# Expert units of a two-layer recurrent kernel: weights in tiles of their own, units placed in three stretches, new step orders

### What does this kernel compute?

```python
def _L1_attn_ref(x, ...):            # 8 heads, D = 128
    def step(S, inputs):
        q_t, k_t, v_t, g_t, b_t = inputs
        S = S * jnp.exp(g_t)[..., None]
        kv = jnp.einsum('bhd,bhdv->bhv', k_t, S)
        delta = b_t[..., None] * (v_t - kv)
        S = S + k_t[..., None] * delta[:, :, None, :]
        o = jnp.einsum('bhd,bhdv->bhv', q_t, S)
        return (S, o)
def _L1_ffn_ref(x, W1, b1, W2, b2, Wg, bg):     # D_MODEL 128, D_FF 512, 4 experts
    gate_logits = jnp.einsum('bld,de->ble', x, Wg) + bg
    idx = jnp.argmax(jax.nn.softmax(gate_logits, axis=-1), axis=-1)
    h = jax.nn.gelu(jnp.einsum('bld,edf->belf', x, W1) + b1[None, :, None, :], approximate=False)
    y = jnp.einsum('belf,efd->beld', h, W2) + b2[None, :, None, :]
    return jnp.einsum('beld,ble->bld', y, jax.nn.one_hot(idx, N_EXPERTS))
xn = _layernorm(x, axis=-1)
x = x + _L1_attn_ref(xn, ...) * _silu(_L1_ffn_ref(xn, ...))
```

### Which lines change?

The expert weights get tiles of their own (e_w1, e_w2, e_wg), and the second load is dropped. Of the early units, 0 to 5 stay in the fill; 6 to 15 and the first choice move into a list FIRST for head 0's turn. The 16 late units start at the head of LAST. Hidden values, choice masks and banks move to other places, GpSimd's clearing of gmt and aqk is done whole at the start, and the Gelu table is loaded by hand in places. In the steady turns GpSimd's list is rotated: the levels up to 3a of the next head are in the turn before. The lists of ScalarE and VectorE for TURN, FIRST and LAST are left out below; they are reordered in the same way.

```diff
@@ -74,7 +74,7 @@
...
 EARLY_UNITS = EARLY_EXPERTS * F1
-NARROW_UNITS = EARLY_UNITS + 2 * F1
+NARROW_UNITS = EARLY_UNITS + 3 * F1
 def after(eng, sem, count):
@@ -129,39 +129,49 @@
 TURN = {
-    "pe": """L1a -C0d -C0s L1b -C1r +Pa -C1d Va -C1s -C2r X1 -C2d L2a -C2s -C3r +Pk G1 -C3d L2b L3a -C3s -C4r
-        -C4d -C4s L3b -C5r X2 -C5d Vb -C5s +Pq -C6r L4a -C6d G2 -C6s L4b -C7r L5a -C7d X3 Pg -Oa -Ob
-        G3 +Pv L5b X4 L6a G4 L6b -Na X5 -Nb G5 +M0 +L0a +M2 +L0b -Wa -Wb X6 Ka Kb G6 +M4""".split(),
...
-    "pool": """L1a L1b L2a L2b L3a L3b L4a L4b L5a -Oa -Ob L5b L6a L6b +L0a +L0b +J""".split(),
+    "pe": """L1a M4 -C0d -C0s L1b -C1r +Pa -C1d -C1s -C2r -C2d L2a Va -C2s X1 -C3r +Pk -C3d -C3s G1 Vb -C4r L2b
+        -C4d -C4s X2 -C5r L3a L3b -C5d -C5s +Pq -C6r L4a -C6d G2 -C6s L4b -C7r L5a -C7d X3 Pg -Oa
+        -Ob +Pv G3 L5b X4 L6a G4 L6b -Na X5 -Nb G5 +M2 +M0 +L0a -Wa -Wb +L0b X6 Ka Kb G6""".split(),
...
+    "pool": """L3b L4a L4b L5a -Oa -Ob L5b L6a L6b +L0a +L0b +J +L1a +L1b +L2a +L2b +L3a""".split(),
 }
 FILL = {
-    "pe": """Pa u0 b u1 l0 u2 Pk d0 u3 d1 u4 l1 u5 u6 d2 u7 l2 Pq d3 d4 u8 d5 u9 d6 d7 d8 u10 u11 d9 u12 Pv d10
-        u13 d11 l3 u14 d12 u15 d13 d14 d15 M0 x L0a M2 L0b M4""".split(),
-    "act": """Ba Ue b Ul v0 v1 v2 m0 Pk v3 v4 e0 m1 F v5 v6 v7 Pq v8 w0 v9 h1 Sk m2 Sq v10 Z v11 Pv w1 Q v12 v13
-        v14 m3 v15 h2 w2 w3 x""".split(),
-    "dve": """E T01 T02 T03 T11 T12 T13 Sq D Dq T21 T22 T23 s0 b x M3 M4""".split(),
-    "pool": """L0a L0b J x""".split(),
+    "pe": """b u0 Pa l0 u1 Pk u2 d0 l1 d1 u3 Pq l2 d2 u4 Pv l3 L0a d3 L0b d4 u5 x0 M0 M2 d5 M4""".split(),
+    "act": """b Ba Ue Ul g0 v0 m0 Pk v1 e0 m1 F h1 Sk Pq v2 m2 v3 Sq Z Pv v4 Q m3 w0 x0 v5""".split(),
+    "dve": """b E x0 T01 T02 T03 T11 T12 T13 D Sq Dq T21 T22 T23 M3 M4""".split(),
+    "pool": """L0a L0b J""".split(),
+}
+FIRST = {
+    "pe": """u6 L1a u7 +Pa L1b d6 L2a +Pk X1 G1 L2b u8 X2 d7 L3a u9 d8 L3b +Pq d9 u10 G2 L4a d10 u11 L4b X3 d11
+        u12 G3 d12 u13 L5a X4 d13 u14 L5b d14 u15 L6a d15 +Pv G4 X5 Va L6b Vb G5 +L0a +L0b Pg X6 Ka
+        +M0 +M2 Kb x1 G6""".split(),
...
+    "pool": """L1a L1b L2a L2b L3a L3b L4a L4b L5a L5b L6a L6b +L0a +L0b +J +L1a +L1b +L2a +L2b +L3a""".split(),
 }
 LAST = {
-    "pe": """-C0d -C0s -C1r L1a L1b -C1d -C1s -C2r -C2d X1 -C2s L2a -C3r -C3d -C3s L2b L3a -C4r G1 -C4d Va L3b
-        -C4s X2 -C5r L4a -C5d G2 -C5s L4b -C6r Vb -C6d X3 -C6s L5a z0 L5b -C7r G3 -C7d u16 Pg -Oa X4
-        -Ob G4 -Na u17 d16 -Nb u18 X5 L6a L6b u19 d17 G5 -Wa d18 u20 X6 -Wb Ka u21 Kb d19 u22 G6 d20
-        C0d d21 C0s z1 u23 C1r u24 C1d l4 C1s u25 C2r d22 C2d d23 C2s u26 C3r d24 C3d l5 C3s u27 l6
-        C4r u28 C4d d25 C4s u29 C5r u30 C5d d26 C5s d27 C6r d28 C6d u31 C6s d29 C7r l7 d30 C7d d31
-        Oa Ob Na Nb Wa Wb""".split(),
...
-    "pool": """L1a L1b L2a L2b L3a L3b L4a L4b L5a L5b -Oa -Ob L6a L6b Oa Ob""".split(),
+    "pe": """M4 u16 L1a L1b -C0d Va -C0s u17 -C1r d16 u18 -C1d Vb -C1s X1 L2a L2b -C2r d17 -C2d d18 -C2s u19 G1
+        L3a L3b -C3r X2 -C3d u20 -C3s d19 -C4r u21 -C4d G2 L4a L4b -C4s u22 -C5r L5a X3 -C5d d20
+        -C5s G3 -C6r u23 -C6d L5b X4 -C6s d21 -C7r G4 -C7d u24 Pg -Oa -Ob u25 d22 -Na -Nb X5 L6a L6b
+        G5 -Wa d23 u26 -Wb d24 X6 u27 G6 Ka d25 Kb u28 C0d d26 C0s l4 C1r d27 C1d d28 C1s u29 C2r l5
+        C2d u30 C2s u31 C3r d29 C3d C3s l6 C4r C4d C4s d30 C5r C5d C5s l7 C6r C6d C6s C7r C7d d31 Oa
+        Ob Na z0 Nb Wa z1 Wb""".split(),
...
+    "pool": """L3b L4a L4b L5a -Oa -Ob L5b L6a L6b Oa Ob""".split(),
 }
+
 def l1_attention(nc, xn, s_acc, y_out, beta, square, masks, packs, e, x1, out):
@@ -228,22 +238,34 @@
...
         e_w1, e_w2, e_wg, e_vec = e["w1"], e["w2"], e["wg"], e["vec"]
-        e_hid = [half_of(kq[:, 1, n // 2, :], n % 2) for n in range(4)]
+        e_hid = [half_of(x[:, 1, :], n) for x in (kst, vs) for n in range(2)]
         e_y = [None] + [half_of(x[:].rearrange("p c v -> p (c v)"), n) for x, n in ((st, 0), (st, 1), (dl, 0))]
...
         y1_late = sb("y1_late", [HALF])
-        w1_late, w2_late, wg_late = (at, ar), (cq, aw), sumt
-        hid_late = [half_of(x[:], n) for x in (cv, al) for n in range(2)]
+        hid_late = [half_of(x[:], n) for x in (cq, aw) for n in range(2)]
         y_late = [None, y1_late[:]] + [half_of(ks[:, 0, :], n) for n in range(2)]
...
         above_late = [x.bitcast(U32) for x in (half_of(gt[:, 0, :], 0), half_of(gt[:, 0, :], 1), half_of(kst[:, 0, :], 0))]
-        unit_late = lambda pair, n: chunk(pair[(n - EARLY_UNITS) // (2 * F1)], (n - EARLY_UNITS) % (2 * F1))
-        e_above = [half_of(x[:, 1, :], n).bitcast(U32) for x, n in ((gmt, 0), (gmt, 1), (aqk, 0))]
+        e_above = [x.bitcast(U32) for x in (half_of(gt[:, 1, :], 0), half_of(gt[:, 1, :], 1),
+                                            half_of(dl[:].rearrange("p c v -> p (c v)"), 1))]
         e_b1, e_b2, e_bg = e_vec[:, 0:E1 * F1], e_vec[:, E1 * F1:E1 * (F1 + 1)], e_vec[:, E1 * (F1 + 1):E1 * (F1 + 2)]
-        b_up, b_down, b_logit = (b_l[0], b_l[1], b_g[0]), (b_g[1], b_o[0]), b_o[1]
-        down_late, l_late = (b_x[1], b_x[1], b_g[1], b_x[1]), b_x[0]
+        b_logit, l_late = b_g[0], b_x[0]
+        def up_bank(n):
+            if n < F1:
+                return b_l[n % 2]
+            if n < EARLY_UNITS:
+                return b_o[0]
+            return b_x[0] if n < NARROW_UNITS else (b_l[0], b_l[1], b_g[0])[n % 3]
+        def down_bank(x):
+            if x < E1:
+                return b_o[1] if x else b_g[1]
+            return b_g[1] if x == 2 * E1 - 1 else b_x[1]
         counters = Counters(nc, ctx)
...
@@ -328,22 +349,20 @@
         def turns(engine, step):
-            def steps(i, p, before=True, behind=True):
-                for s in TURN[engine]:
+            def steps(table, i, p):
+                for s in table[engine]:
                     if s[0] == "-":
-                        if before:
-                            step(s[1:], i - 1, 1 - p)
+                        step(s[1:], i - 1, 1 - p)
                     elif s[0] == "+":
-                        if behind:
-                            step(s[1:], i + 1, 1 - p)
+                        step(s[1:], i + 1, 1 - p)
                     else:
                         step(s, i, p)
             for s in FILL[engine]:
                 step(s, 0, 0)
-            steps(0, 0, before=False)
+            steps(FIRST, 0, 0)
             for j in range(ITEMS // 2 - 1):
-                steps(2 * j + 1, 1)
-                steps(2 * j + 2, 0)
+                steps(TURN, 2 * j + 1, 1)
+                steps(TURN, 2 * j + 2, 0)
             for s in LAST[engine]:
                 if s[0] == "-":
                     step(s[1:], ITEMS - 2, 0)
@@ -366,15 +385,6 @@
...
             counters.start(sp)
-            sp.wait_ge(stat, upto(stat, ITEMS - 1))
-            sp.wait_ge(sqr, upto(sqr, ITEMS - 1))
-            sp.wait_ge(qqd, upto(qqd, ITEMS - 1))
-            for n in range(2):
-                sp.dma_start(w1_late[n].rearrange("p (e k) -> p e k", k=F1 * P),
-                             e["w1_in"][:, 2 * n:2 * n + 2]).then_inc(late_in, 16)
-                sp.dma_start(w2_late[n].rearrange("p (e f k) -> p e f k", f=F1, k=P),
-                             e["w2_in"][:, 2 * n:2 * n + 2]).then_inc(late_in, 16)
-            sp.dma_start(wg_late.rearrange("p (e k) -> p e k", k=P), e["wg_in"]).then_inc(late_in, 16)
             for half in range(2):
...
@@ -403,17 +413,14 @@
...
                 if s == "u":
-                    narrow = EARLY_UNITS <= n < NARROW_UNITS
-                    after(pe, e_gelu, n if narrow else n - 2)
-                    w = unit_late(w1_late, n) if late(n) else chunk(e_w1[:, e], f)
-                    mm(b_x[0][:] if narrow else b_up[n % 3][:], w, xn[:, cols(g)]).then_inc(e_up, 1)
+                    after(pe, e_gelu, n - 1 if n < F1 else n if n < NARROW_UNITS else n - 2)
+                    mm(up_bank(n)[:], chunk(e_w1[:, e], f), xn[:, cols(g)]).then_inc(e_up, 1)
                 if s == "d":
...
                     if f == 0:
-                        after(pe, e_out, n // F1 if n // F1 == E1 + 1 else n // F1 - 1)
-                    w = unit_late(w2_late, n) if late(n) else e_w2[:, e, f, :]
-                    bank = down_late[e] if late(n) else b_down[n // F1 % 2]
-                    mm(bank[:], w, (hid_late if late(n) else e_hid)[n % 4], start=(f == 0),
+                        after(pe, e_out, (0, 0, 2, 3, 0, 5, 6, 0)[n // F1])
+                    mm(down_bank(n // F1)[:], e_w2[:, e, f, :], (hid_late if late(n) else e_hid)[n % 4], start=(f == 0),
                        stop=(f == F1 - 1)).then_inc(e_down, 1)
...
@@ -425,15 +432,17 @@
...
                         pe.wait_ge(e_gelu, NARROW_UNITS)
-                    w = chunk(wg_late, n % E1) if n >= E1 else e_wg[:, n % E1, :]
-                    mm((l_late if n >= E1 else b_logit)[:], w, xn[:, cols(n // E1)]).then_inc(e_prod, 1)
-                if s == "x":
```

(82 more changed lines are left out.)

### What did one profiled run look like?

How to read it: one execution, slowest core, us unless ns; L and a number is a source line. 1 busy time by engine, 2 the same in 40 slices (tenths; PEclk the granted TensorE clock), 3 DMA queues, 4 the chain that set the end, 5 groups by cost and what they waited for, 6 DMA issues and landing times.

```text
span 614.7 us, 21735 instructions; the slowest of 8 cores (610.9 to 614.7 us)
## 1 busy us (share of the span) xinstructions
PE 520.6 (85%) x9459; PEld 341.2 (56%) x9459; DVE 409.9 (67%) x667; ACT 369.9 (60%) x630; POOL 302.0 (49%) x333
## 2 busy tenths in 40 slices
PE   1676567996589899899899989989998986999995
PEld 0333224443367576576666667657666764866552
DVE  6876932576696769768778876976877783324227
ACT  3126367894664765766667577576756743337544
POOL 0000002009767658857866865885685675632001
PEclk9999698997698899989989989998988995579998
DMA  8800000000000000000000000000000004000000
GB/s 238 284 0 1 1 0 1 1 0 3 3 4 3 2 3 4 2 3 4 3 4 3 3 3 4 3 2 3 4 3 2 3 3 156 4 3 1 0 2 34
DMA packets 5374, 12.28 MB, mean 20 GB/s; under 512 B 480, under 2 KB 2592, under 8 KB 4896
## 3 DMA queue, kind: packets, MB, share of 16 engines
q1 hardware_dynamic: 5280, 10.89, 5.6%
HBM read 10.37 MB, written 0.52 MB: 18 GB/s over the span
## 4 chain that ended last, share of the span: by engine, by line
PE 52%; DVE 11%; ACT 11%; issue 9%; POOL 1%; DVEq 0%; ACTq 0%; SPq 0%; POOLq 0%
PE bank L395 39%; PE wide L395 11%; PE bank L400 2%; DVE aw L871 1%; DVE al L874 1%; ACT aw L766 1%; ACT at L690 1%; DVE st L998 1%; ACT L683 1%; DVE ks L888 1%; ACT at L758 1%; DVE gm L958 1%; ACT dl L796 1%; ACT osb L803 1%; ACT cq L779 1%
## 5 line engine op out<-in xcount | busy, mean ns | idle before, releaser
L1075 POOL TENSOR_TENSOR kq<-kq,dec 128x512 f32<-128x512 f32 x96 | 115.0, 1198 | 69.0 <-PE bank L395 66.7
L395 PE MATMUL wide<-xn,packs 128*128 128x512 f32 x128 | 69.2, 667 | 4.8 <-SPq L109 3.6
L395 PE MATMUL bank<-kq,ks 128*32 128x32 f32 (+2 forms) x2944 | 67.2, 213 | 6.4 <-POOL ks L1078 5.4
L395 PEld LDWEIGHTS bank<-kq,ks 128*32 128x32 f32 (+1 forms) x2944 | 55.5, 123 | 24.7 <-issue 10.8
L1078 POOL TENSOR_TENSOR ks<-ks,dec 128x256 f32<-128x256 f32 x96 | 65.0, 678 | 0.0
L1063 POOL TENSOR_TENSOR o<-o,q 128x512 f32<-128x512 f32 x16 | 22.5, 1404 | 79.4 <-ACT o L801 79.4
L796 ACT ACTIVATE dl<-bank 128x128 f32<-128x128 f32 x64 | 17.8, 278 | 72.0 <-PE bank L395 71.9
L1075 POOL TENSOR_TENSOR kq<-kq,al 128x512 f32<-128x512 f32 x16 | 26.3, 1646 | 55.5 <-PE bank L395 55.5
L395 PEld LDWEIGHTS bank<-gm,akk 32*32 32x32 f32 (+1 forms) x2432 | 40.0, 120 | 17.7 <-issue 10.5
L395 PE MATMUL bank<-gm,akk 32*32 32x16 f32 (+2 forms) x2432 | 45.5, 194 | 2.6 <-issue 2.2
L998 DVE SCALAR_TENSOR_TENSOR st<-st,etot,bank 128x128 f32<-128x128 f32 x48 | 16.6, 347 | 45.7 <-PE bank L395 45.6
(11 more groups left out here) (268 smaller groups left out, 1274.4 us busy)
## 6 DMA issues: line engine op xcount, KB each, us to landing
packs<-in_packs SPq DMA_DIRECT2D x1, 2104.0 KB, 17.0
z_wab<-in_wab SPq DMA_DIRECT2D x1, 1152.0 KB, 10.8
kst<-in_w SPq DMA_DIRECT2D x1, 1024.0 KB, 15.2
vs<-in_w SPq DMA_DIRECT2D x1, 1024.0 KB, 15.8
z_x_tok<-in_x SPq DMA_DIRECT2D x2, 256.0 KB, 4.8
z_x_chan<-in_x_t SPq DMA_DIRECT2D x1, 512.0 KB, 8.3
at<-in_w SPq DMA_DIRECT2D x1, 512.0 KB, 6.5
cq<-in_w SPq DMA_DIRECT2D x1, 512.0 KB, 7.4
```

The lines of the kernel that those rows point to most:

```text
L395: return nc.tensor.matmul(out, lhsT, rhs, start=start, stop=stop, **tile)
L1075: G.tensor_tensor(x, x, ahead[:, part].unsqueeze(1).unsqueeze(3).to_broadcast([P, 2, n // 2, h]), ALU.mult).then_inc(lup, 1)
```

### How fast was the old version?

| what | value |
|---|---|
| time, median of 3 runs | 616.83 us (616.39 to 618.14) |
| span of the profiled execution, slowest core | 614.7 us |
| TensorE (PE) busy | 520.6 us, 85% |
| VectorE (DVE) busy | 409.9 us, 67% |
| ScalarE (ACT) busy | 369.9 us, 60% |
| GpSimd (POOL) busy | 302.0 us, 49% |
| mean granted TensorE clock, slowest core | 0.916 |

### What happened to the run time?

New time over old: 1.0395, so slower.

The changed kernel takes 642.85 us (median of 4 runs, 638.36 to 648.36), the kernel before 616.61 us in the same comparison: a ratio of 1.0395, with a 95% interval of 1.0346 to 1.0443. It is 26 us slower, where 588 us had been forecast. In some executions one die runs several per cent slower than the other, whatever the kernel; such runs are left out of every ratio and of the times given with the experiments, so a ratio need not be that of two medians.

A forecast was written before the change was run, and what follows sets the result against it. Outside the opening stretch TensorE was taken to bound the kernel. From 617 us, 17 came off at the beginning (24 less, 7 more) and 12 in the last turn, none in the steady turns: 588 us, range 575 to 603.

The forecast's parts named there:

- The six turns between: zero, give or take 1 us each: Six steady turns: new orders, but unchanged TensorE work and already 93% full, so no change, give or take 1 us each.
- The prediction's rival: Steady turns: new order with GpSimd's rotated levels opens gaps, 6 us longer each, ending near 622 us; slower had 0.07.
- First stretch: 24 us less: From 95.2 to 151.6: ten units moved out save 17 us, choice and clearing no longer in between another 7 us.
- The second term: First stretch, 137.87 to 149.55: choice and clearing leave the chain, half kept as ordinary head work; 7 us less.
- First turn: 7 us more: First head's turn: with 17 us of units it holds 48 us of TensorE work and grows from 46.3 to 53 us.
- Last turn: 12 us less: From 508 to 540: expert units from the first step, no weight transfer awaited, most of the clock back; 12 us less.

### Why was the prediction wrong?

The forecast was 588 us with 0.90 on faster; the kernel took 642.9 us against 616.6 us. Below, the first stretch runs from 95 us to step M4 of head 0 (a short product that each head has once), the first turn from there to M4 of head 1, the six steady turns to M4 of head 7, and the last turn to the end. Medians are over the eight cores of one profiled execution.

**The main cause of the measured outcome is the new order of the steady turns.** With the old steady lists put back and the expert part left as changed, the kernel stood at 1.0016 times the kernel before (0.9939 to 1.0094), and the six steady turns, 313.6 us before and 340.1 us after, took 315.1 us. Within that order the step that weighs most of those tried is a pair of copies on VectorE (Eg, gmc into gmt), put ahead of the addition (Wb) that frees TensorE's next bank. It makes TensorE wait 1.29 to 1.38 us at the end of each turn, and behind 37 of the 48 waits (six turns, eight cores) the granted clock fell to the lower level within 2.7 us. With that one step moved ahead in the kernel before, and nothing else, the six turns took 346.2 us in place of 313.6. Moved back in the changed kernel it returned 9.6 us. With the sums for TensorE's next short product (M4) ahead of it as well, and three steps of TensorE's list put back, 17.3 us were returned. 9.2 us of the loss are not traced to a step.

**"The six turns between: zero, give or take 1 us each" is the step that failed most.** It was argued from unchanged work and from turns that are 93% full. The work was unchanged, and the turns still grew by 4.4 us each: idle time rose by 7.8 us in six turns, which is 1.3 us a turn and a little beyond the 1 us allowed. What was left out is the clock: at the lower level a turn spent 4.6 us before and 10.9 us after (27.3 and 65.1 us over six), worth another 3 us. The prediction's rival was of this kind: gaps from the new order with GpSimd's rotated list, 6 us in each turn and a time near 622 us (by its own terms, 588 and 36, it is 624); slower had 0.07. Its sum was too low because it set the full gains of the ends against it. The gap that was found comes from VectorE's order; the rotation was not tried alone.

**"First stretch: 24 us less" failed.** On core 4 it went from 49.2 to 42.9 us. (The forecast cut this stretch later, at 151.6 us, so only its sum with the first turn compares in full.) TensorE's work did leave: busy time times clock fell from 43.45 x 0.95 = 41.3 us to 32.19 x 0.83 = 26.7 us. But the stretch was not bound by TensorE once the units were gone. Idle time rose from 5.8 to 10.7 us, and the lower clock took 3.3 us more (5.5 after, 2.2 before). The second term, 7 us for the choice and the clearing, was half of 11.7 us, so 5.8 by its own rows. TensorE's wait for VectorE ahead of M4, behind the choice, did shrink, as the waits before and after say:

```profile
PE wide L395 <- DVE gam L922: 5.0, 1, 5.0
PE wide L405 <- DVE gam L932: 0.8, 1, 0.8
```

The chain that ended last, core 4 of the changed kernel (it answers to the chain rows of before):

```profile
111.62 1.28 ACT L694
...
112.92 0.70 ACT kst L659
...
113.66 4.36 PE bank L405 x6
...
123.15 1.28 ACT L659
...
124.45 0.70 ACT vs L659
...
125.19 1.12 PE bank L405 x2
```

The entries without a tile, of 1.28 us, are table loads of ScalarE: eight stand in this stretch, seven before. Behind two of them TensorE waits for a Gelu, as the waits of that stretch say:

```profile
PE bank L405 <- ACT kst L659: 3.0, 1, 3.0
PE bank L405 <- ACT vs L659: 2.9, 1, 2.9
```

Fewer units among the Gelus, logits and activations of the projections mean a ScalarE that changes tables for few units at a time, and a TensorE with nothing to do meanwhile. That the loads themselves set the length was read from the chain, not tested.

**"First turn: 7 us more" was mis-sized.** It was 11.6 us more on core 4 (48.5 to 60.1). The forecast of 53 us had 48 us of work and 5 us of anything else. Busy time times clock rose from 30.3 to 50.1 us, 19.8 us where twenty products of 0.86 us make 17.2 us; idle time was 5.0 us, and about 5 us lost to the clock (55.09 x 0.09) had no place in the sum. With the first stretch the two together were to be 17 us shorter and were 5.3 us longer on core 4, 7.3 us in the median of the cores. Part of the 7.3 us comes from two cores with a granted clock of 0.81 over much of it: other executions with the same lists there had 1.8 to 8.9 us, none a gain.

**"Last turn: 12 us less" was right in mechanism and nearly in size.** It became 10.7 us shorter on core 4, 9.5 us in the median. The clock of its first 39 us rose from 0.53 to 0.94 with units there from the first step; the dropped weight load and the units were not tried apart. The waits of VectorE on TensorE's products for st in a window of 50 us fell from 15.1 us to 8.0 us:

```profile
DVE st L1008 <- PE bank L405: 8.0, 5, 2.2
```

Summed by the medians: 7.3 more at the beginning, 26.5 more in the six turns, 9.5 less at the end, 24.3 us in all, against 26.2 us measured.

### What carries over to other kernels?

In a turn that repeats, look for the step that frees the bottleneck engine's next buffer, and see what stands ahead of it on its own engine: with one step put ahead of it in the kernel before, TensorE waited 1.8 to 2.3 us there, and each turn grew by 5.4 us, most of it by the fallen clock. A change that bundles work moved out of one stretch with a new order of the loop should be priced as two changes, since here the loop ran six times and outweighed both ends. And before work is taken out of a stretch, ask which engine binds it afterwards.

### What did the runs show of the hardware?

The same two copies of 64x512 take 1.59 us in one place and 2.63 us in another. One takes 0.41 us at its shortest, and in the changed kernel the longest took 1.63 us, beside a GpSimd that multiplies without a pause. The Trainium skill, page "SBUF — State Buffer", section "SBUF: two separate sides", says that GpSimd and some of VectorE's instructions share one pair of ports, which one instruction holds to its end while the other engine waits. The trace agrees: in the changed kernel the second copy ended at 361.64 us, 0.28 us behind a product of GpSimd that ran from 359.74 to 361.36. With the copies behind the sums, where one product of GpSimd runs beside them, the pair was back at 1.59 us. What share of the loss the longer copies have, apart from their place, was not measured.

A gap of 1.3 to 2.3 us on TensorE that comes back in each turn was mostly followed by a stretch at the lower level: within 2.7 us in 37 of 48 turns of the changed kernel (gaps of 1.29 to 1.38 us), and in 47 of 48 with Eg moved ahead in the kernel before (1.79 to 2.29 us). There the six turns had 77.2 us at the lower level in place of 27.3 us, for 11.0 us more idle time. The Trainium skill, page "TensorE: Matmul & The Clock Gate", section "HAM oscillation — how this bites in real kernels", describes a wait in every pass of a loop after which the clock has to be won back every time. The trace agrees for most turns, and the price of the clock was about twice the gap's own: of the 32.6 us that those six turns grew by, 11.0 us are idle time and 21.6 us are left for the clock.
